# A state-space, expert and feed-forward layer: new static orders of the five engines, and lists of their own for the last two and a half batches

### Which function is being tuned?

```python
# x [8, 1024, 128], state 16 per channel, 4 experts with 512 hidden units, feed-forward 384
delta = softplus(x @ Wd + bd); Bm = x @ WB + bB; Cm = x @ WC + bC; A = -exp(A_log)
def step(h, inps):                              # scanned over the 1,024 tokens of a batch
    x_t, d_t, B_t, C_t = inps
    bar_A = exp(minimum(d_t[:, :, None] * A, 2.0))
    bar_B = clip(d_t[:, :, None] * B_t[:, None, :], -2.0, 2.0)
    h = clip(bar_A * h + bar_B * x_t[:, :, None], -100.0, 100.0)
    return h, sum(h * C_t[:, None, :], -1) + x_t * D_param
flat = ssm_out.reshape(-1, d)
routing = softmax(flat @ Wr + br)               # top expert of each token and its weight
hid = silu(flat @ up_w[e] + up_b[e]); sel = hid @ down_w[e] + down_b[e]   # e: the token's top expert
out = ssm_out + sel * top1_w;  a = layernorm(out) * ln_w + ln_b
x1 = layernorm(x + a)
x2 = layernorm(x1 + (silu(x1 @ wg.T/127) * (x1 @ wu.T/127)) @ (wdn.T/127))   # returned
```

### What does the change do?

No task and no semaphore changes; only the static lists do. The loop's lists are rotated by one or two iterations and reordered within. On VectorE `centre` 0 and `affine` 0 of the batch in the feed-forward stage now stand between `scan` 5 and `scan_rest` 5 of the batch being scanned, where they stood behind `scan_rest` 5; `dx` moves from behind step 10 to behind `scan` 13. On GpSimd `gather` 7 moves from before the product of step 4 to behind that of step 5. On TensorE `b_spread` 0 moves behind `ff_down` 0 and the first `ff_part`. The `..._LAST` lists grow: they now hold everything from the third or fourth step of the last batch on, with what is left of the two batches before it; on VectorE the last batch's scans come there first, with nearly nothing between them.

```diff
 PE_ORDER = [
...
-    (-1, "spread", 11, 0), (-2, "down", 2), (-1, "add", 7), (-2, "sort_turn", 2), (-1, "spread", 11, 1),
-    (-2, "up", 3), (0, "b_spread", 0), (-3, "ff_down", 0), (-3, "ff_part", 0, 0), (-3, "ff_part", 0, 1),
...
+    (-2, "spread", 11, 0), (-3, "down", 2), (-2, "spread", 11, 1), (-3, "sort_turn", 2), (-3, "up", 3),
+    (-4, "ff_down", 0), (-4, "ff_part", 0, 0), (-1, "b_spread", 0), (-4, "ff_part", 0, 1), (-2, "add", 8),
...
 ]
...
 DVE_ORDER = [
-    (-1, "bound", 1), (-1, "over"), (-3, "router_pick"), (-4, "ff_mul", 1, 0), (-4, "ff_mul", 1, 1), (-2, "scan", 14),
+    (-4, "stats", 0, 0), (-2, "scan_rest", 4), (-4, "aggr", 0, 0), (-2, "scan", 5), (-4, "centre", 0),
+    (-4, "affine", 0), (-4, "stats", 0, 1), (-2, "scan_rest", 5), (-4, "aggr", 0, 1), (-2, "scan", 6),
+    (-2, "scan_rest", 6), (-2, "scan", 7), (-1, "delta"), (-2, "scan_rest", 7), (-4, "combine", 1), (-2, "scan", 8),
+    (-4, "stats", 1, 0), (-2, "scan_rest", 8), (-4, "aggr", 1, 0), (-4, "ff_mul", 0, 0), (-4, "ff_mul", 0, 1),
+    (-2, "scan", 9), (-1, "b_max"), (-4, "ff_mul", 0, 2), (-4, "centre", 1), (-2, "scan_rest", 9), (-2, "scan", 10),
+    (-2, "scan_rest", 10), (-1, "bc_low"), (-4, "affine", 1), (-4, "stats", 1, 1), (-4, "aggr", 1, 1),
+    (-2, "scan", 11), (-1, "bound", 0), (-2, "scan_rest", 11), (-4, "stats", 0, 2), (-4, "aggr", 0, 2),
+    (-2, "scan", 12), (-2, "scan_rest", 12), (-2, "scan", 13), (-1, "dx"), (-3, "router_pick"), (-2, "scan_rest", 13),
+    (-1, "bound", 1), (-1, "over"), (-4, "ff_mul", 1, 0), (-4, "ff_mul", 1, 1), (-2, "scan", 14),
     (-4, "ff_mul", 1, 2), (-2, "scan_rest", 14), (-1, "flag"), (-4, "stats", 1, 2), (-4, "aggr", 1, 2),
     (-2, "scan", 15), (-2, "scan_rest", 15), (-1, "scan", 0), (-1, "scan_rest", 0), (-1, "scan", 1),
-    (-1, "scan_rest", 1), (-1, "scan", 2), (-1, "scan_rest", 2), (-2, "router_shift"), (-1, "scan", 3), (-2, "slots"),
-    (-3, "combine", 0), (-1, "scan_rest", 3), (-3, "stats", 0, 0), (-1, "scan", 4), (-3, "aggr", 0, 0),
-    (-1, "scan_rest", 4), (-1, "scan", 5), (-1, "scan_rest", 5), (-3, "centre", 0), (-3, "affine", 0),
-    (-3, "stats", 0, 1), (-3, "aggr", 0, 1), (-1, "scan", 6), (0, "b_max"), (-1, "scan_rest", 6), (-1, "scan", 7),
-    (0, "delta"), (-1, "scan_rest", 7), (-3, "combine", 1), (-1, "scan", 8), (-3, "stats", 1, 0),
-    (-1, "scan_rest", 8), (-3, "aggr", 1, 0), (-3, "ff_mul", 0, 0), (-3, "ff_mul", 0, 1), (-1, "scan", 9),
-    (-3, "ff_mul", 0, 2), (-3, "centre", 1), (-1, "scan_rest", 9), (-1, "scan", 10), (-1, "scan_rest", 10),
-    (0, "bc_low"), (-3, "affine", 1), (0, "dx"), (-3, "stats", 1, 1), (-3, "aggr", 1, 1), (-1, "scan", 11),
-    (0, "bound", 0), (-3, "stats", 0, 2), (-3, "aggr", 0, 2), (-1, "scan_rest", 11), (-1, "scan", 12),
-    (-1, "scan_rest", 12), (-1, "scan", 13), (-1, "scan_rest", 13),
+    (-1, "scan_rest", 1), (-1, "scan", 2), (-2, "router_shift"), (-1, "scan_rest", 2), (-2, "slots"), (-1, "scan", 3),
+    (-3, "combine", 0), (-1, "scan_rest", 3), (-1, "scan", 4),
 ]
 POOL_ORDER = [
-    (-3, "prod", 14), (-3, "prod", 15), (-2, "prod", 0), (-4, "gather", 0), (-4, "gather", 1), (-4, "gather", 2),
-    (-2, "prod", 1), (-4, "gather", 3), (-4, "gather", 4), (-2, "prod", 2), (-4, "gather", 5), (-4, "gather", 6),
-    (-3, "scatter", 0), (-3, "scatter", 1), (-3, "scatter", 2), (-2, "prod", 3), (-4, "rstd", 0, 0),
-    (-3, "scatter", 3), (-3, "scatter", 4), (-4, "gather", 7), (-2, "prod", 4), (-4, "rstd", 0, 1), (-2, "prod", 5),
-    (-3, "scatter", 5), (-3, "scatter", 6), (-3, "scatter", 7), (-2, "prod", 6), (-2, "prod", 7), (-4, "rstd", 1, 0),
-    (-1, "bc_rest"), (-2, "prod", 8), (-2, "prod", 9), (-1, "bound_input"), (-4, "rstd", 1, 1), (-2, "prod", 10),
-    (-4, "rstd", 0, 2), (-2, "prod", 11), (-2, "prod", 12), (-2, "prod", 13), (-3, "x_shift", 0), (-3, "x_shift", 1),
-    (-4, "rstd", 1, 2),
+    (-4, "prod", 5), (-6, "gather", 7), (-5, "scatter", 5), (-5, "scatter", 6), (-5, "scatter", 7), (-4, "prod", 6),
+    (-4, "prod", 7), (-6, "rstd", 1, 0), (-3, "bc_rest"), (-4, "prod", 8), (-4, "prod", 9), (-3, "bound_input"),
+    (-6, "rstd", 1, 1), (-4, "prod", 10), (-6, "rstd", 0, 2), (-5, "x_shift", 0), (-4, "prod", 11), (-4, "prod", 12),
+    (-4, "prod", 13), (-4, "prod", 14), (-6, "rstd", 1, 2), (-5, "x_shift", 1), (-4, "prod", 15), (-3, "prod", 0),
+    (-5, "gather", 0), (-5, "gather", 1), (-3, "prod", 1), (-5, "gather", 2), (-5, "gather", 3), (-5, "gather", 4),
+    (-3, "prod", 2), (-5, "gather", 5), (-4, "scatter", 0), (-4, "scatter", 1), (-5, "gather", 6), (-3, "prod", 3),
+    (-5, "rstd", 0, 0), (-4, "scatter", 2), (-4, "scatter", 3), (-4, "scatter", 4), (-3, "prod", 4),
+    (-5, "rstd", 0, 1),
 ]
...
 PE_LAST = [
-    (-1, "warm"), (-1, "x_turn", 0), (-1, "x_rest", 0), (-1, "ff_up", 0, 0), (-1, "ff_up", 0, 1), (-1, "ff_up", 0, 2),
...
+    (-1, "skip"), (-1, "spread", 3, 0), (-1, "spread", 3, 1), (-2, "logits"), (-1, "add", 0), (-1, "spread", 4, 0),
+    (-1, "spread", 4, 1), (-1, "add", 1), (-1, "spread", 5, 0), (-1, "spread", 5, 1), (-1, "add", 2),
+    (-1, "spread", 6, 0), (-1, "add", 3), (-1, "spread", 6, 1), (-1, "add", 4), (-1, "spread", 7, 0),
+    (-1, "spread", 7, 1), (-1, "spread", 8, 0), (-2, "rank"), (-1, "spread", 8, 1), (-1, "add", 5),
+    (-1, "spread", 9, 0), (-1, "spread", 9, 1), (-1, "add", 6), (-1, "spread", 10, 0), (-1, "spread", 10, 1),
+    (-1, "spread", 11, 0), (-1, "spread", 11, 1), (-1, "add", 7), (-1, "add", 8), (-1, "spread", 12, 0),
+    (-1, "spread", 12, 1), (-1, "add", 9), (-1, "spread", 13, 0), (-1, "add", 10), (-1, "spread", 13, 1),
+    (-1, "add", 11), (-1, "spread", 14, 0), (-1, "spread", 14, 1), (-2, "sort_turn", 0), (-1, "add", 12),
+    (-1, "spread", 15, 0), (-2, "up", 0), (-2, "up", 1), (-1, "spread", 15, 1), (-2, "down", 0), (-1, "add", 13),
...
 ]
...
 DVE_LAST = [
-    (-1, "affine", 1), (-1, "stats", 1, 1), (-1, "aggr", 1, 1), (-1, "ff_mul", 0, 0), (-1, "ff_mul", 0, 1),
-    (-1, "ff_mul", 0, 2), (-1, "stats", 0, 2), (-1, "ff_mul", 1, 0), (-1, "ff_mul", 1, 1), (-1, "ff_mul", 1, 2),
...
+    (-1, "scan_rest", 2), (-1, "scan", 3), (-1, "scan_rest", 3), (-1, "scan", 4), (-1, "scan_rest", 4),
+    (-1, "scan", 5), (-2, "router_shift"), (-1, "scan_rest", 5), (-1, "scan", 6), (-1, "scan_rest", 6),
+    (-1, "scan", 7), (-1, "scan_rest", 7), (-2, "slots"), (-1, "scan", 8), (-1, "scan_rest", 8), (-1, "scan", 9),
+    (-1, "scan_rest", 9), (-1, "scan", 10), (-1, "scan_rest", 10), (-1, "scan", 11), (-1, "scan_rest", 11),
+    (-1, "scan", 12), (-1, "scan_rest", 12), (-1, "scan", 13), (-1, "scan_rest", 13), (-1, "scan", 14),
+    (-3, "combine", 0), (-3, "combine", 1), (-1, "scan_rest", 14), (-1, "scan", 15), (-1, "scan_rest", 15),
+    (-2, "router_pick"), (-3, "stats", 1, 0), (-3, "stats", 0, 0), (-3, "aggr", 1, 0), (-3, "aggr", 0, 0),
+    (-3, "centre", 0), (-3, "affine", 0), (-3, "stats", 0, 1), (-3, "aggr", 0, 1), (-1, "router_shift"),
+    (-1, "slots"), (-3, "centre", 1), (-3, "affine", 1), (-3, "stats", 1, 1), (-3, "aggr", 1, 1),
...
 ]
...
 POOL_LAST = [
-    (-1, "x_shift", 1), (-2, "rstd", 1, 2), (-1, "gather", 0), (-1, "gather", 1), (-1, "gather", 2),
...
+    (-3, "gather", 3), (-1, "prod", 1), (-1, "prod", 2), (-1, "prod", 3), (-1, "prod", 4), (-3, "gather", 4),
+    (-3, "gather", 5), (-1, "prod", 5), (-3, "gather", 6), (-1, "prod", 6), (-1, "prod", 7), (-2, "scatter", 0),
+    (-2, "scatter", 1), (-2, "scatter", 2), (-1, "prod", 8), (-2, "scatter", 3), (-2, "scatter", 4),
+    (-2, "scatter", 5), (-1, "prod", 9), (-2, "scatter", 6), (-1, "prod", 10), (-2, "scatter", 7), (-1, "prod", 11),
+    (-3, "gather", 7), (-1, "prod", 12), (-1, "prod", 13), (-1, "prod", 14), (-1, "prod", 15), (-3, "rstd", 0, 0),
+    (-3, "rstd", 0, 1), (-1, "scatter", 0), (-1, "scatter", 1), (-1, "scatter", 2), (-3, "rstd", 1, 0),
...
 ]
...
```

More of the change, by code:

```diff
@@ new lines @@
+    (-4, "ff_down", 0), (-4, "ff_part", 0, 0), (-1, "b_spread", 0), (-4, "ff_part", 0, 1), (-2, "add", 8),
+    (-4, "ff_part", 0, 2), (-3, "down", 3), (-2, "add", 9), (-2, "spread", 12, 0), (-3, "up", 4),
+    (-2, "spread", 12, 1), (-3, "up", 5), (-2, "add", 10), (-3, "down", 4), (-2, "spread", 13, 0), (-4, "x_turn", 1),
+    (-2, "spread", 13, 1), (-3, "up", 6), (-2, "add", 11), (-4, "x_rest", 1), (-3, "down", 5), (-4, "ff_up", 1, 0),
+    (-2, "spread", 14, 0), (-4, "ff_up", 1, 1), (-3, "down", 6), (-3, "up", 7), (-1, "b_spread", 1),
@@ new lines @@
+    (-4, "ff_up", 1, 2), (-4, "ff_down", 1), (-4, "ff_up", 1, 3), (-4, "ff_up", 1, 4), (-2, "spread", 14, 1),
+    (-3, "down", 7), (-4, "ff_part", 1, 0), (-4, "ff_up", 1, 5), (-3, "up", 8), (-4, "ff_part", 1, 1),
+    (-4, "ff_part", 1, 2), (-3, "up", 9), (-2, "spread", 15, 0), (-2, "spread", 15, 1), (-3, "down", 8),
+    (-3, "up", 10), (-3, "down", 9), (-1, "spread", 0, 0), (-2, "add", 12), (-1, "spread", 0, 1), (-3, "down", 10),
+    (-2, "add", 13), (-2, "add", 14), (-1, "spread", 1, 0), (-2, "add", 15), (-1, "spread", 1, 1), (0, "z"),
@@ new lines @@
```

(94 more changed lines are left out.)

57 lines of the change are left out of this document (13 added, 44 removed), and 6 rows, old and new, of the table SP_ORDER.

### What does the profiler show before the change?

The page is one execution under the profiler, slowest core; times in us unless marked ns, Lnnn a source line. Parts: engine busy times, 40 slices in busy tenths (PEclk is TensorE's granted clock), DMA queues, the critical chain, the costliest instruction groups (busy, mean ns, idle before and its releaser), DMA issues.

```text
span 902.9 us, 14264 instructions
## 1 busy us (share of the span) xinstructions
PE 661.3 (73%) x4264; PEld 535.5 (59%) x4322; DVE 726.7 (80%) x1458; ACT 516.4 (57%) x972; POOL 559.5 (62%) x452
## 2 busy tenths in 40 slices
PE   3365667877789768986988669986897489728856
PEld 1153445755588547864777548854786368717725
DVE  4699997789998999889979999799989995543152
ACT  5443164766576746775777538675776247425513
POOL 1357558658865876488757876589658835762051
PEclk8587676997899869997999679987998699959968
DMA  3333435685358544765557535863585347434410
GB/s 103 126 131 101 148 128 154 241 262 178 121 191 252 198 148 158 221 201 169 190 191 238 188 96 192 237 221 120 188 257 167 121 149 228 151 126 126 138 36 24
DMA packets 82088, 149.32 MB, mean 165 GB/s; under 512 B 9404, under 2 KB 51144, under 8 KB 81992
## 3 DMA queue, kind: packets, MB, share of 16 engines
q1 hardware_dynamic: 69192, 135.13, 46.6%
q0 software_dynamic: 4096, 8.40, 2.9%
q10 hardware_dynamic: 8704, 4.72, 1.8%
HBM read 132.80 MB, written 15.40 MB: 164 GB/s over the span
## 4 chain that ended last, share of the span: by engine, by line
DVE 32%; PE 21%; issue 19%; POOL 12%; ACT 8%; DMA 6%; SPq 1%; DVEq 1%; ACTq 0%; POOLq 0%
DVE state L1234 8%; DVE state L1248 6%; POOL prod L1280 4%; DVE psB L1229 4%; PE psT L711 4%; PE psU L697 4%; PE psY L567 3%; DMA weights<-in_w_pack 3%; DVE moe L1153 2%; DVE attn L1201 2%; DVE bst L1171 2%; POOL chosen_out L1309 2%; ACT decay L823 2%; POOL rows_in L1301 2%; PE psB L561 2%
## 5 line engine op out<-in xcount | busy, mean ns | idle before, releaser
L1280 POOL TENSOR_TENSOR prod<-state,c_wide 128x1024 f32<-128x1024 f32 x128 | 301.6, 2363 | 100.9 <-DVE state L1248 62.2
L1229 DVE TENSOR_TENSOR psB<-dx,psB 128x512 f32<-128x512 f32 x256 | 167.2, 684 | 24.8 <-PE psB L561 15.3
L823 ACT ACTIVATE decay<-delta,a_sb 128x1024 f32<-128x1024 f32 x128 | 140.4, 1141 | 61.0 <-DVE state L1248 59.5
L561 PE MATMUL psB<-parts,sel 128*128 128x512 bf16 x199 | 88.6, 448 | 115.8 <-DVE state L1248 58.6
L1248 DVE TENSOR_TENSOR_SCAN state<-decay,state,psB 128x512 f32<-128x512 f32 x128 | 163.2, 1275 | 8.5 <-issue 0.2
L567 PE MATMUL psY<-ident,prod 128*128 128x128 f32 x1024 | 161.9, 314 | 2.7 <-POOL prod L1280 1.1
L1234 DVE TENSOR_TENSOR_SCAN state<-decay,psB 128x512 f32<-128x512 f32 x128 | 155.0, 1211 | 0.0
L567 PEld LDWEIGHTS psY<-ident,prod 128*128 128x128 f32 x1024 | 146.5, 166 | 11.5 <-issue 5.4
L864 ACT ACTIVATE hid<-psU,weights 128x128 f32<-128x128 f32 x352 | 100.5, 369 | 60.6 <-PE psU L697 56.5
L561 PEld LDWEIGHTS psB<-parts,sel 128*128 128x128 bf16 x256 | 27.3, 107 | 160.5 <-DVE state L1234 94.4
L697 PE MATMUL psU<-yT_sorted,weights 128*128 128x128 f32 x704 | 99.5, 287 | 17.3 <-DMA weights<-in_w_pack 10.7
(11 more groups left out here) (163 smaller groups left out, 1116.2 us busy)
## 6 DMA issues: line engine op xcount, KB each, us to landing
c_wide<-c_rows SPq DMA_DIRECT2D x128, 512.0 KB, 5.1
weights<-in_w_pack SPq DMA_DIRECT2D x88, 514.0 KB, 4.3
xT_sb<-in_xT SPq DMA_DIRECT2D x8, 512.0 KB, 4.4
y_sorted<-rows_in SPq DMA_DIRECT2D x16, 256.0 KB, 3.2
rows_out<-result SPq DMA_DIRECT2D x16, 256.0 KB, 5.1
xt<-in_x SPq DMA_DIRECT2D x8, 512.0 KB, 5.1
out<-x ACTq DMA_DIRECT2D x16, 256.0 KB, 2.4
y_sorted<-rows_in SPq DMA_DIRECT2D x8, 192.0 KB, 4.4
```

Source lines behind the costliest of these rows:

```text
L561: pe.matmul(tokens(psB, c, h), sel[:, s, :], parts[:, c.n % 2, h * HALF:h * HALF + c.hw], start=True, stop=True).then_inc(b_ready, 1)
L823: nc.scalar.activation(decay[:, g % NDECAY, w], delta[:, n % 2, w], ACT.Exp, scale=a_sb[:, s:s + 1]).then_inc(decay_ready, 1)
L1229: v.tensor_tensor(tokens(psB, c, h), dx[:, n % 2, h * HALF:h * HALF + c.hw], tokens(psB, c, h), ALU.mult).then_inc(inp_ready, 1)
L1280: g_.tensor_tensor(prod[:, g % NPROD, w], state[:, g % NSTATE, w], c_wide[:, g % NC, w], ALU.mult).then_inc(prod_ready, 1)
```

### What were the times without the change?

| what | value |
|---|---|
| median of the three timed runs | 902.92 us |
| profiled execution, its own time | 904.75 us |
| its span | 902.9 us |
| VectorE busy | 726.7 us (80%) |
| TensorE matmul busy | 661.3 us (73%) |
| GpSimd busy | 559.5 us (62%) |
| ScalarE busy | 516.4 us (57%) |
| product of dx and B in PSUM, 256 of 128x512 | 167.2 us, 684 ns each |
| first scans, 128 of 128x512 | 155.0 us, 1211 ns each; first starts at 34.3 us, last at 774.9 us |
| second scans, 128 of 128x512 | 163.2 us, 1275 ns each |
| GpSimd's products, 128 of 128x1024 | 301.6 us, 2363 ns each |

### What was predicted before the run?

The prediction took VectorE to bound the steady part. From 903 us it took 21 for less stretching, added 4 for new waits and took 6 for the end: 880 us, range 853 to 905.

### Did it help?

Change in run time: -4.5%.

| | before | after |
|---|---|---|
| median | 902.86 us (4 runs, 893.50 to 906.85) | 863.33 us (4 runs, 854.52 to 864.81) |
| profiled execution, its own time | 904.75 us | 854.52 us |
| span | 902.9 us | 852.7 us |

The ratio is 0.9551 with a 95% interval of [0.9467, 0.9635]: 4.5% faster. The profiled execution of the changed kernel is the shortest of its four, so differences between the two profiles (50.2 us in all) overstate the medians' 39.5 us by 10.7 us.

What follows compares the result with a forecast made beforehand.

Steps and rivals of the forecast that it cites:

- the loop: Steady batches: about 3 of 4.9 us a batch of stretching back, 21 us over seven batches, of which new waits take some 4.
- the end: Last batch and tail: scans end some 25 us sooner, near 45 us of TensorE work moves behind them; net gain about 6 us.
- the last batch's bare scans: Last batch on VectorE: scans run almost bare, near 65 us instead of 92, ending some 25 us sooner relative to their start.
- half goes into the gaps: Tail: half of near 45 us of displaced TensorE work fits the gaps of a tail with 77.9 us of work in 126.
- The strongest rival: Tail: displaced work queues before the last batch's chain, tail grows 45 us, about 918 us; chance 0.11 for slower by over 2%.
- less contention between VectorE and GpSimd: Steady batches: operations stretched beside GpSimd's products cost 4.9 us a batch; about 3 come back, 21 us over seven batches.
- centre and affine of the first half: VectorE, step 5: standing ahead of the second scan, they run while the product of step 5 can't yet run; not priced separately.
- one more gather ahead of that product: GpSimd after combine 1, which keeps its place: a gather and three scatters now come before the next product; not priced separately.
- new waits take some 4: Loop: b_spread 0 moves behind a feed-forward group on TensorE and GpSimd's products stay on VectorE's heels, costing some 4 us.
- the first half's spread: TensorE in the loop: b_spread 0 moves behind a feed-forward group, one of two reasons for new waits of some 4 us.

### Why was the prediction right in direction and range, and where its terms missed?

The prediction was 880 us with a range of 853 to 905; measured were 863.33 us, faster as forecast, within the range and 17 us under the point. Both of its terms, for the loop and for the end, came out larger than forecast, and the range was wide enough to hold that.

**The main cause.** The gain has two parts of like size, and each was run alone. With the end lists alone the kernel took 0.9714 of before, with the loop lists alone 0.9744, with both 0.9551. In the traces of the two kernels the time from the last batch's first scan to the end fell from 222.6 to 201.0 us, and it is 201.0 with the end lists alone too; the start of the last batch moved from 680.3 to 651.7 us. The second number is less sure: with the old loop lists and the new end that start was at 672.1 us, with the new loop lists and the old end at 657.8, so the loop's share is 14 to 29 us in the profiles. The end lists gain because the last batch's scans run nearly without other work between them (97.1 to 66.3 us) while two thirds of what was displaced fits into TensorE's idle time in the tail; the loop lists gain because VectorE waits less for TensorE's spread of the maxima and fewer of its operations meet a product of GpSimd.

**The end: right mechanism, gain mis-sized.** The forecast was 25 us won on the last batch's bare scans and most of that lost in the tail, net about 6 (half of the 45 us that it moves there is 22.5, which would leave 2.5). Won were 30.8 (97.1 to 66.3 us), lost 9.2 (125.5 to 134.7), net 21.6. The term that was most off is "half goes into the gaps" of 45 us of moved TensorE work. It was 30.1 us (77.5 to 107.6), and over two thirds of it went into gaps. Before, two waits held 27.5 of TensorE's 48.0 us of idle time in the tail: 18.0 us for a norm in front of the feed-forward and 9.5 us for the last gather. Waits of TensorE in the tail, before:

```profile
PE psD L721 <- ACT attn L885: 18.0, 2, 15.9
PE psB L601 <- DMA chosen_out<-rows_out,slot: 9.5, 1, 9.5
```

and after, where the longest is 5.1 us:

```profile
PE psD L791 <- ACT x L955: 5.4, 2, 5.1
PE psT L778 <- issue: 2.5, 3, 1.3
```

A chain of latencies (router, scatter, experts, gather, norms) took most of the old tail, and of the 30.1 us of TensorE's work put beside it 20.9 fitted into its gaps. The granted clock of the tail, a mean over stretches at its two levels of 1.2 and 2.4 GHz, was 0.91 with the engine busier, against 0.81 before; how much of the small price is due to that was not separated. The strongest rival, that the moved work would queue in front of the last batch's chain and make the tail 45 us longer, did not happen.

**The loop: right direction, and half of it for the reason given.** The forecast was 3 us a batch less contention between VectorE and GpSimd, 21 us in seven batches, less some 4 for a longer wait on TensorE, net 17; in the traces the last batch starts 28.6 us earlier (10.1 of it before the third batch). Of the 18.5 us in batches 3 to 7, VectorE's busy time gave 9.3 and its idle time 9.2. The stretched operations shrank by 12.1 us in five batches, 2.4 a batch, of which dx, now stretched by a product in its turn, took 3.5 back. Most of it came from the second half of a batch and not from centre and affine of the first half, which the forecast put first. Affine of the first half lost its one collision of 2.7 us, but that of the second half now meets another of GpSimd's products in every batch (3.24 us instead of 1.14), and the group rose from 20.4 to 21.9 us. Centre fell from 16.4 to 12.4 us. Combine gave most (20.8 to 11.2 us), as the next product now starts 2.5 us behind its start in every batch, where in three of six it had started within 1.2 us. The forecast had named a likely cause of that, one more gather ahead of that product, without a price of its own; with the gather back in its old place, and two other moves taken back with it, one combine of five collided again.

**The step that failed outright** is "new waits take some 4". VectorE's waits did not grow by 4 us: the wait for TensorE's spread of the maxima of B fell by 12.0 us in batches 3 to 7 (18.6 to 6.6), and all of VectorE's idle time there by 9.2. The prediction looked at the first half's spread, where nothing waits, and not at the second half's, which cost 3.7 us a batch. That wait is the end of a chain of ScalarE and TensorE, 9.5 us in both kernels. The new order puts dx and the router's pick into it. With those two put back the wait returned from 7.9 to 20.8 us over the run and the kernel took 873.3 us (0.9622 of before, against 0.9551); with two tasks of TensorE moved ahead of the spread of step 14 in the old kernel the wait stayed at 23.5 us, so that piece of TensorE's order did not do it.

**Left out** were the 10.1 us won before the third batch. Of them 8.7 are in the second batch: VectorE's waits for TensorE fell there from 7.7 to 5.0 us, and one cast took 2.37 us before and 0.21 after; the cause of both is open. With the new loop lists and the old end the third batch starts at 185.4 us, with the old loop lists and the new end at 193.3, so most of it belongs to the loop.

**What stays open.** How many microseconds the contention alone is worth in time. Centre and affine of the first half and the gather moved in the old kernel gave 0.9843, and the same moves and that of the maxima of B taken back in the changed one gave 874.4 us (0.9638), but the first still had its collisions in its profile and the second lost mostly to waits for TensorE (7.1 us for the transposed maxima, 18.8 instead of 9.6 us for the spreads). That run and the one with dx put back both had the longer wait for the spreads; as it was 17.8 us in the run with the new loop and the old end, too, it is not shown that the moves made it longer. Nor is it shown what a spread of the maxima further forward in TensorE's list would give, though the maxima are ready 49 us before TensorE reads them.

### What carries over to other kernels?

- Before changing a busy engine's list, list its waits by place. Where the chain that ends a wait isn't shortened, put work that no one needs soon in front of it.
- Give operations that collide a distance, not only an order: where the next product started within 1.2 us of the start of 1.1 us of work they collided, in some batches and not in others of the same kernel; with 2.5 us they never did in these traces.
- Let the last pipelined rounds have lists of their own: push the last scans of the busiest engine forward and fill the tail, where the engines mostly wait for each other, with what was displaced. Here two thirds of the displaced TensorE work fitted in.
